# A four-layer graph network on one core: bet4 added by transfers in the last pass, layer 1b scaled and summed per column

**Profiler page.** How to read it: one execution, slowest core, us unless ns; L and a number is a source line. 1 busy time by engine, 2 the same in 40 slices (tenths; PEclk the granted TensorE clock), 3 DMA queues, 4 the chain that set the end, 5 groups by cost and what they waited for, 6 DMA issues and landing times. The chain is left out here.

```text
span 5605.0 us, 86394 instructions
## 1 busy us (share of the span) xinstructions
PE 3776.0 (67%) x26030; PEld 3230.6 (58%) x26030; DVE 4826.1 (86%) x10875; ACT 3512.7 (63%) x8535; POOL 3650.5 (65%) x2658
## 2 busy tenths in 40 slices
PE   6789774017777677776455556888676767677775
PEld 1189761007777677776455555888555555455553
DVE  8979679029999699997988886999999999699998
ACT  0033110019999877775766764555688888588888
POOL 6767777867888768887688887999566666100000
PEclk9889995559999999999666667999888888899998
DMA  7899999989999999998999998999888887555554
GB/s 275 291 336 393 354 346 250 241 229 377 382 382 381 321 298 312 313 313 243 364 342 352 346 349 266 365 366 365 302 250 250 254 253 219 159 203 203 203 203 153
DMA packets 615390, 1653.82 MB, mean 295 GB/s; under 512 B 116899, under 2 KB 269472, under 8 KB 614940
## 3 DMA queue, kind: packets, MB, share of 16 engines
q1 hardware_dynamic: 339018, 1198.44, 59.2%
q0 software_dynamic: 191296, 141.86, 15.3%
q10 hardware_dynamic: 84626, 308.14, 13.9%
HBM read 887.50 MB, written 760.59 MB: 294 GB/s over the span
## 5 line engine op out<-in xcount | busy, mean ns | idle before, releaser
L1381 PE MATMUL ps<-ident,big 128*128 128x128 f32 x6664 | 913.6, 287 | 846.4 <-ACT big L710 251.5
L1381 PEld LDWEIGHTS ps<-ident,big 128*128 128x128 f32 x6664 | 792.3, 148 | 891.4 <-issue 868.2
L1389 PE MATMUL ps<-weight,big 128*128 128x128 f32 x7840 | 1000.4, 282 | 82.4 <-DVE big L1181 71.6
L1389 PEld LDWEIGHTS ps<-weight,big 128*128 128x128 f32 x7840 | 945.7, 197 | 123.0 <-issue 121.3
L532 POOL DMA_INDIRECT edge_sums<-scatter_rows,scatter_index x392 | 685.4, 1748 | 133.1 <-issue 116.8
L1407 PE MATMUL ps<-ident,edges_key 128*128 128x128 f32 x1176 | 284.9, 331 | 619.0 <-DVE same_target L1066 521.0
L1407 PEld LDWEIGHTS ps<-ident,edges_key 128*128 128x128 f32 x1176 | 145.1, 157 | 745.6 <-DVE same_target L1066 603.6
L636 ACT ACTIVATE big<-ps 128x1280 f32<-128x1280 f32 (+2 forms) x392 | 411.5, 1050 | 251.2 <-PE ps L1389 158.0
L1454 PE MATMUL ps<-big,same_target 128*128 128x128 f32 x2352 | 476.8, 320 | 135.8 <-ACT scatter_rows L616 134.4
L1457 PE MATMUL ps<-scatter_rows,same_target 128*128 128x128 f32 x3104 | 566.6, 314 | 0.0
L517 POOL DMA_INDIRECT big<-layer_sums,edges_index x392 | 436.6, 1114 | 163.5 <-issue 108.6
(11 more groups left out here) (193 smaller groups left out, 10482.0 us busy)
## 6 DMA issues: line engine op xcount, KB each, us to landing
big<-state SPq DMA_DIRECT2D x294, 640.0 KB, 7.4
state<-big SPq DMA_DIRECT2D x196, 640.0 KB, 8.1
edge_sums<-zeros ACTq DMA_DIRECT2D x196, 512.0 KB
big<-edge_sums SPq DMA_DIRECT2D x196, 512.0 KB, 5.6
big<-in_x_dram SPq DMA_DIRECT2D x194, 512.0 KB, 7.6
projected_1a<-big SPq DMA_DIRECT2D x98, 640.0 KB
big<-projected_1a SPq DMA_DIRECT2D x98, 640.0 KB, 8.4
projected_1b<-big SPq DMA_DIRECT2D x98, 640.0 KB
```

Source lines behind the costliest of these rows:

```text
L1381: last = nc.tensor.transpose(out[:, g - cols[0], :], a[:, g * D:(g + 1) * D], ident[:, :])
L1389: last = nc.tensor.matmul(out[:, g, :], a[:, g * D:(g + 1) * D], weight[:, :], start=True, stop=True)
```

**Starting point.**

- time, median of 3: 5614.41 us (5604.29 to 5660.73)
- the profiled execution: time / span: 5607.12 us / 5605.0 us
- busy share of the span: PE, DVE, ACT, POOL: 67%, 86%, 63%, 65%
- last pass, about 4831 to 5605 us; 5200 to 5400: DVE, ACT busy: 186.65 and 177.59 of 200 us
- layer 1b, about 1960 to 2630 us; 2300 to 2500: DVE, ACT busy: 200.00 and 152.24 of 200 us
- HBM traffic over the span: 294 GB/s

**Reference program.**

```python
# layer 1, second convolution (1b); dinv is the inverse root of the in-degree with self-loop
h = x @ W; norm = dinv[src] * dinv[dst]
agg = segment_sum(h[src] * norm[:, None], dst, n) + b
...
# layer 3
out = agg / deg[:, None]
h = x @ lin_w.T + lin_b + out
mu = mean(h); var = mean((h - mu) ** 2)
y = ln_gamma * (h - mu) * rsqrt(var + 1e-5) + ln_beta     # gam4, bet4
x = layernorm(x + y)
```

**Change tried.** In the last pass a slot of xin6 is first filled with bet4 from an SBUF tile (`zeros`, rewritten once that tile has no other use); then GpSimd's queue issues a transfer that adds the state from DRAM onto it. TensorE so projects state + bet4, and the projection of bet4 is subtracted from the lin bias during preparation. VectorE's addition of bet4 is gone, its scaling by gam4 stands ahead of the reciprocal, and it writes two output columns (LOW = 2) in place of one; ScalarE writes six in place of seven. In layer 1b ScalarE scales by cDD = cD * cD, and VectorE computes at3 * cD + yt3 in ten operations of one column each, in place of one addition and one multiplication of the whole tile.

```diff
@@ -139,6 +139,7 @@
         Wrs = sb("weight_relations", [P, R * D])
         b0B, b2B, blB, g4B, e4B = (sb(f"row_{n}", [P, D]) for n in ("b0", "b2", "bl", "gam4", "bet4"))
         b1C, b3C, g3C, e3C = (sb(f"col_{n}", [P, 1]) for n in ("b1", "b3", "gam3", "bet3"))
+        e4C = sb("col_bet4", [P, 1])
         centre = sb("centre", [P, 2 * (4 + R)])
 
         bl_parts, bl_rows, ones = sb("bl_parts", [P, 3, D], BF16), sb("bl_rows", [P, D], BF16), sb("ones", [P, P], BF16)
@@ -262,7 +263,7 @@
         CONSTS, KEYS_PADDED = range(1, 3)
         WEIGHTS, ROOTS, BN_ROOT = range(1, 4)
         consts_in = sem("consts_in")
-        N_CONST = 15 + 6
+        N_CONST = 16 + 6
         pchain = sem("pool_chain")
         prep = sem("vector_prep_chain")
         onehot = sem("onehot")
@@ -271,6 +272,9 @@
         last_table, lat_table = sem("last_table"), sem("later_table")
         trash_in, zeros_in = sem("trash_zeroed"), sem("tables_zeroed")
         targets = sem("scatter_indices_ready")
+        squared = sem("squared_roots_ready")
+        beta_ready, beta_projected, beta_wide = (sem(n) for n in ("beta_column_wide", "beta_projected", "beta_rows_wide"))
+        beta_in, on_beta = sems("beta_in", UE), sems("state_on_beta", UE)
         roots_by_node, roots_out = sem("degree_roots_by_node_ready"), sem("degree_roots_stored")
 
         key_in = sem("key_row_in")
@@ -297,13 +301,13 @@
 
         p0 = node_pass("x_T xT_in proj biased z_out", xl=0, zs=0)
         w2 = node_pass("v ua chain2 var sd rs fin x_out x_T xT_in proj z_out")
-        w3 = node_pass("y a v x_T xT_in proj scaled z_out msg")
+        w3 = node_pass("y v x_T xT_in proj scaled z_out msg")
         w4 = node_pass("v xz u sq ssq sd rs x_out x_T xT_in proj msg")
         p4 = node_pass("x_T xT_in proj z za v vs vs_T vs_in v_T vT_in stats", zs=3)
         w5 = node_pass("mask hT leaky h_back ua chain3 var sd rs fin x_out")
-        p6 = node_pass("x_T xT_in proj sq ssq y gam xb ua stats sums squares var sd scale fin o_low o_out", xs=0)
+        p6 = node_pass("x_T xT_in proj sq ssq y gam ua stats sums squares var sd scale fin o_low o_out", xs=0)
         state_in, slot_in, state_stored = sems("state_in", UE), sems("slot_rows_in", UE), sems("state_stored", UE)
-        LOW = 1
+        LOW = 2
         LAG = 2
         bn_chain = sem("bn_chain")
 
@@ -353,7 +357,7 @@
                          Wr.rearrange("r i o -> i r o")).then_inc(consts_in, 16)
             for a, s in ((b0B, b0), (b2B, b2), (blB, bl), (g4B, gam4), (e4B, bet4)):
                 sp.dma_start(a[:, :], s.unsqueeze(0).to_broadcast([P, D])).then_inc(consts_in, 16)
-            for a, s in ((b1C, b1), (b3C, b3), (g3C, gam3), (e3C, bet3)):
+            for a, s in ((b1C, b1), (b3C, b3), (g3C, gam3), (e3C, bet3), (e4C, bet4)):
                 sp.dma_start(a[:, :], s.rearrange("(p o) -> p o", o=1)).then_inc(consts_in, 16)
             sp.wait_ge(vector_at, RAW_ZERO)
             for i, s in enumerate((src, dst, edge_type)):
@@ -414,7 +418,7 @@
                     q = s % U
                     wait(sp, w3["x_T"], t - U + 1)
                     sp.dma_start(at3[:, q, 0:ED], A1b[t]).then_inc(zin_in[q], 16)
-                    wait(sp, w3["a"], t - U + 1)
+                    wait(sp, w3["v"], t - U + 1)
                     sp.dma_start(yt3[:, q, :], Y1[t]).then_inc(xin_in[q], 16)
                 if live(t - 8):
                     b, q = t - 8, (s - 8) % U
@@ -472,9 +476,10 @@
                 if live(t):
                     q = s % U
                     wait(sp, p6["ua"], t - UL + 1)
-                    sp.dma_start(xin6[:, s, :], Xb[t]).then_inc(slot_in[s], 16)
+                    sp.dma_start(xin6[:, s, :], zeros[:, :]).then_inc(beta_in[s], 16)
                     wait(sp, p6["proj"], t - U + 1)
                     sp.dma_start(zin6[:, q, :], Zb[t]).then_inc(zin_in[q], 16)
+            sp.wait_ge(beta_wide, 1)
             steps(sp, NB, 0, p6_loads, UL)
 
             sp.wait_ge(trash_in, 16 * 5)
@@ -600,6 +605,12 @@
                     rows_out("w5", Z[:, :], DST, sca_row, b, (s - DEPTH["w5"]) % UE)
             each(NB, DEPTH["w5"], w5_body)
             after_w5(pool)
+
+            def p6_body(t, s, live):
+
+                pool.wait_ge(beta_in[s], nth(0, t, s, slots=UL))
+                nc.gpsimd.dma_start(xin6[:, s, :], Xb[t], accum_op=ALU.add).then_inc(on_beta[s], 16)
+            each(NB, 0, p6_body)
 
         @block.scalar
         def _(act):
@@ -734,8 +745,9 @@
                     act.wait_ge(xin_in[q % U], nth(1, b, q % U))
                     for c in range(C):
                         last = nc.scalar.activation(yt3[:, q % U, c * D:(c + 1) * D], yt3[:, q % U, c * D:(c + 1) * D],
-                                                    ACT.Copy, scale=cD[:, bass.ds(b * C + c, 1)])
+                                                    ACT.Copy, scale=cDD[:, bass.ds(b * C + c, 1)])
                     last.then_inc(w3["y"].sem, 1)
+            act.wait_ge(squared, 1)
             steps(act, NB, LEAD + 8, w3_body, UE)
             after_w3(act)
 
@@ -945,6 +957,10 @@
                 link(nc.vector.tensor_scalar(centre[:, 2 * i + 1:2 * i + 2], centre[:, 2 * i:2 * i + 1], 1.0 / D, None,
                                              ALU.mult))
                 link(nc.vector.tensor_scalar(a, a, centre[:, 2 * i + 1:2 * i + 2], None, ALU.subtract))
+
+            nc.vector.tensor_copy(matrices[:, 0:P], e4C[:, 0:1].to_broadcast([P, P])).then_inc(beta_ready, 1)
+            dve.wait_ge(beta_projected, 1)
+            link(nc.vector.tensor_tensor(blB[:, :], blB[:, :], ps[:, 3, 0:D], ALU.subtract))
             nc.vector.memset(ones[:, :], 1.0)
             nc.vector.memset(bl_rows[:, :], 0.0)
             link(nc.vector.tensor_copy(bl_parts[:, 0, :], blB[:, :]))
@@ -1056,6 +1072,7 @@
             by_slot = cslot[:, :].rearrange("p (b k i) -> p b k i", k=K, i=2)
             for i, a in enumerate((cS, cD)):
                 link(nc.vector.tensor_copy(slots(a), by_slot[:, :, :, i]))
+            nc.vector.tensor_tensor(cDD[:, :], cD, cD, ALU.mult).then_inc(squared, 1)
             after_edges(dve, "e0")
 
             def same_targets(phase, b, s):
@@ -1116,7 +1133,7 @@
             steps(dve, NB, 6, w2_body, UE)
             after_w2(dve)
 
-            link(nc.vector.tensor_tensor(cDD[:, :], cD, cD, ALU.mult))
+            dve.wait_ge(squared, 1)
 
             def w3_body(t, s, live):
                 c, r = t - 5, (s - 5) % U
@@ -1130,14 +1147,15 @@
                     dve.wait_ge(zin_in[q], nth(1, b, q))
                     dve.wait_ge(gathered[(s - 1) % UE], group(GATHERS["w3"], b, (s - 1) % UE))
                     wait(dve, w3["y"], b + 1)
-                    nc.vector.tensor_tensor(at3[:, q, :], at3[:, q, :], yt3[:, q, :], ALU.add).then_inc(w3["a"].sem, 1)
+                    for k in range(C):
+                        a = at3[:, q, k * D:(k + 1) * D]
+                        last = nc.vector.scalar_tensor_tensor(out=a, in0=a, scalar=cD[:, b * C + k:b * C + k + 1],
+                                                              in1=yt3[:, q, k * D:(k + 1) * D], op0=ALU.mult, op1=ALU.add)
+                    last.then_inc(w3["v"].sem, 1)
                 if live(c):
                     wait(dve, w3["scaled"], c + 1)
                     nc.vector.tensor_tensor(g3(wt3[:, r, :]), g3(wt3[:, r, :]), per_feature(b2B, C),
                                             ALU.add).then_inc(w3["z_out"].sem, 1)
-                if live(b):
-                    wait(dve, w3["a"], b + 1)
-                    nc.vector.tensor_tensor(g3(at3[:, q, :]), g3(at3[:, q, :]), per_col(cD, b), ALU.mult).then_inc(w3["v"].sem, 1)
                 if live(t - 6):
                     same_targets("w3", t - 6, s - 6)
             steps(dve, NB, 6, w3_body, UE)
@@ -1282,6 +1300,9 @@
             steps(dve, NB, 9, w5_body, UE)
             after_w5(dve)
 
+            dve.wait_ge(zeros_in, 16 * 4 * NB)
+            dve.wait_ge(trash_in, 16 * 5)
+            nc.vector.tensor_copy(g3(zeros[:, :]), per_feature(e4B)).then_inc(beta_wide, 1)
             link(nc.vector.memset(both["var"][:, :, :], 1.0))
             link(nc.vector.memset(both["mean2"][:, :, :], 0.0))
 
@@ -1304,19 +1325,16 @@
                                                        both["rs"][:, r, G + g:G + g + 1],
                                                        both["shift"][:, r, G + g:G + g + 1], ALU.mult, ALU.add)
                     return last
+                if live(b):
+                    wait(dve, p6["y"], b + 1)
+                    nc.vector.tensor_tensor(g3(y6[:, m, :]), g3(y6[:, m, :]), per_feature(g4B),
+                                            ALU.mult).then_inc(p6["gam"].sem, 1)
                 if rounds(i):
                     wait(dve, p6["sd"], i + 1)
                     wait(dve, p6["y"], min(i - U + 1, NB))
                     wait(dve, p6["o_out"], i - LAG - U + 1)
```

(13 more changed lines are left out.)

**Effect.** Slower: a run takes 1.7% more time than it did.

The changed kernel takes 5723.8 us (median of 4, 5709.6 to 5724.8) where the kernel before, now with four executions, takes 5636.8 us (5604.3 to 5660.7): ratio 1.0166, 95% interval 1.0108 to 1.0224. It is slower, by 1.1 to 2.2%. The profiled executions span 5707.9 and 5605.0 us, so 102.9 us apart.

A forecast was written before the change was run, and what follows sets the result against it. DMA transfers were to bound the last pass at 7.2 us per batch, and VectorE layer 1b. The terms summed to 5614 - 59 - 10 + 10 = 5555 us, taken as 5550 us, range 5490 to 5660.

The forecast's parts named there:

- Step 1: Layer 1b: VectorE, 100% busy, bounds it; short operations save 0.1 to 0.2 us each batch, counted as 10 us.
- Step 2: Layer 1b: ten short operations at 0.27 us, 2.7 us together, replace two wide ones of 2.80 us with overlap.
- Step 3: Last pass: VectorE needs 6.5 us per batch and ScalarE 6.8 us; the preparation costs about 10 us.
- Step 4: Last pass: transfers grow from three to five at 1.46 us each, taken as 7.2 us per batch, 59 us gained.
- The way to a slower kernel that the prediction named: Last pass: adding transfer occupies DMA engines twice as long, 8.5 us per batch, about 5680 us; slower by over 1%: 0.18.

**Why the prediction was wrong.**

The forecast was 5550 us, a gain of 64 us, in the range 5490 to 5660; the kernel takes 5723.8 us, 1.0166 times the time before (interval 1.0108 to 1.0224).

**The main cause: in layer 1b GpSimd's indirect transfers and VectorE lost the step that both kept.** With the fusion alone the kernel takes 1.0124 times the time before (interval 1.0078 to 1.0169), with the last pass's change alone 1.0010 times (0.9962 to 1.0057). In the profiled executions the layer grew from 647 to 736 us; the whole difference of the spans is 103 us. The operations of the fusion are not slow: ten of them take 2.7 us where the two wide ones took 2.8, and VectorE's step shrinks from 6.73 to 6.56 us. But GpSimd's two scatters and two gathers of edge rows fill the step too (6.7 us with the pauses between them), and a transfer that comes too close ahead of VectorE's addition of b2 is held until that addition has ended, for 1 to 3.4 us. In the profile of before, each of the four stood at the same place of every batch once the layer was under way, where it lost at most 0.2 us. In the fused kernel eight batches in a row also went well; in the ninth the second scatter, at the same place within 0.02 us, took 3.62 us in place of 1.68, and from there on batches of 6.6 us alternate with batches of up to 12. That it is where the transfers stand in the step, and not the fused operations as such, shows in another run: with layer 1b alone fused and two of its ten columns cut into halves, so with VectorE working 0.27 us longer per batch, the layer takes 656 us, all its batches but the first and the last three 6.8 to 6.9 us, and the kernel takes 0.993 times the time before (interval 0.9902 to 0.9958), which is the level of the faster executions of the kernel before.

**Step 1, "layer 1b is bounded by VectorE, 100% busy", was the one that failed.** It was half true. VectorE was full, and so was GpSimd: between 2300 and 2500 us of the kernel before it was busy for 163.74 of 200 us with 120 instructions, and 120 pauses of 0.3 us make the other 36. The share of busy time (0.82) hid that. The 10 us that were to be gained there became a loss of 89 in the profiled execution.

**Step 2, the cost of the short operations, was right.** 0.27 us each was forecast, 2.7 us for ten; the timeline of the changed kernel shows 2.70 us.

**Step 3, the compute engines and the preparation of the last pass, was right to 0.3 and 2 us.** VectorE was to need 6.5 us and ScalarE 6.8. Where the data are there in time, a batch takes 7.12 us, ScalarE's root to the next root (5203.85 to 5210.97 us). The preparation was put at 10 us; the first reduction comes 12 us later behind the pass before.

**Step 4, five transfers at 1.46 us each, so 7.2 us per batch and 59 us gained, failed too, in the count and in the price.** A batch has four transfers and not five: fill, addition, edge sums and store, 50 of each in 400 us. Four plain ones at 1.46 us would need 5.8 us, less than the compute engines. The adding one occupies the 16 engines for 2.9 us, and a plain one in its place for 1.7; with the other three at 1.3 to 1.6 the four need about 7.4 us. That the forecast of 7.2 comes near this is luck: a transfer too many stood in for the price of the addition. Nor are the DMA engines filled as in layer 1b, whose share of 1.04 the forecast leaned on: the share is 0.93, and the pass runs at 8.0 us per batch (50 in 400 us) where it ran at 7.8. That is a loss of 13 us in place of a gain of 59. A slot now needs some 15 us from the issue of its fill to the landing of the sum (medians 6.9 and 8.3 us), nearly two batches, and TensorE waits for the sum; how much of the step from 7.4 to 8.0 this makes, no run separates. With the addition taken out of the transfer the pass takes 716 us, a gain of 41, so even plain transfers would not have brought the whole 59. They land later (6.3 to 6.4 us after issue, where the state's one load took 4.6 before), at a DMA share of 0.85. The section "The bandwidth ceiling: the fold count and why AG ≠ RS ≠ AR" of "Collectives: The Full Stack" in the Trainium skill says of the adding transfers of a ReduceScatter that the sum needs two source reads, and gives a measured ratio of 1.93 between the rates of the copying AllGather and of the ReduceScatter. The ratio here is 1.7, in the same direction.

**The way to a slower kernel that the prediction named was the wrong one.** It named the adding transfer at double cost, with 8.5 us per batch and 5680 us. The mechanism is there at 1.7 times, but with five transfers counted for four its 8.5 us were too high (four with one at double cost make 5 x 1.46 = 7.3 us); the pass made 8.0 us per batch, and lost 13 of the 103 us, or some 25 with its start, which came 12 us later. Holding of GpSimd by VectorE was not among the rivals.

**The time before was not one time.** Its executions fall at 5600 to 5627 and at 5648 to 5682 us. That the upper group is the one in which layer 1b has slipped is shown in one profile, of the kernel with the last pass changed alone (704.6 us for the unchanged layer). In the profile of the kernel before, and in that of the last pass changed with a plain transfer, the same layer took 647.0 us. Of the kernel before itself no profile of the upper group exists. The executions with the ten fused operations in one row (both parts, or the fusion alone) all lie at 5695 us or above, and both of their profiles show the slips.

What stays open is the condition for keeping the step. A longer step of VectorE isn't enough by itself: with the fusion and with b2 added in ten short pieces VectorE's step was 7.2 us, its transfers were held from the first batches on, and after ten batches the first of 12 us came. No run separated the 0.27 us of additional length from the shift of the operations behind it.

**What to carry to other kernels.**

When two engines are both full, a saving on one of them can cost time if they disturb each other: look at the busy time plus the short pauses of every engine in the stage, not at the busiest alone. A mean duration that rises for an instruction that nobody changed (the scatter, 1.69 to 2.08 us) names the victim; its end, compared with the ends of the other engine's operations, names what holds it. Count the transfers of a batch one by one, count one that adds at 1.7 plain ones, and put it in only where the DMA engines have that room.

**What the runs showed of the hardware.**

- **GpSimd's indirect transfers are held until certain operations of VectorE have ended.** In the changed kernel scatters of 1.57 us took up to 4.4 us and gathers of 0.98 us up to 4.3. The held scatters ended 1.4 to 1.5 us and the held gathers 0.8 to 0.9 us after the end of the b2 addition, as if each did its work from there. Cutting that addition into ten pieces moved these ends with the last piece and did not free them (gathers 1.56 us on average). Ten short operations with a per-partition scalar mostly let them through: of the gathers that started in their first 1.65 us, 48 of 58 took less than 1.2 us. The section "Key points" of the "GPSIMD Engine Reference" in the Trainium skill says that GpSimd shares its SBUF interfaces with VectorE and contends with VectorE instructions that have two SBUF inputs. The b2 addition has two and fits, and so does the comparison of keys behind it: one of its inputs lies in PSUM, and it lengthened no hold. But the short fused operations have two SBUF inputs as well and mostly let transfers through. So the trace agrees with the rule in part.
- **The hold is all or nothing at its edge.** At the same place in the batch, within 0.02 us, a scatter took 1.7 us eight times in a row and 3.62 us the ninth.
- **Two full engines settle into a common step in one execution and not in another.** In the profile of before every batch of the layer but the first and the last three took 6.7 us; in another execution of the same layer, in the kernel with the last pass changed alone, one batch took 11.9 us and batches of 6.7 to 8.9 us alternated from there to its end.
